# The mask of a local attention as four 64x64 matmuls, with other order lists and banks

**Trace summary.** The page is one execution under the profiler, slowest core; times in us unless marked ns, Lnnn a source line. Parts: engine busy times, 40 slices in busy tenths (PEclk is TensorE's granted clock), DMA queues, the critical chain, the costliest instruction groups (busy, mean ns, idle before and its releaser), DMA issues.

```text
span 248.6 us, 6899 instructions; the slowest of 8 cores (246.6 to 248.6 us)
## 1 busy us (share of the span) xinstructions
PE 216.1 (87%) x2422; PEld 154.7 (62%) x2422; DVE 187.0 (75%) x480; ACT 179.6 (72%) x426; POOL 146.9 (59%) x245
## 2 busy tenths in 40 slices
PE   0767889769999999998898999999998998999780
PEld 0334636345778776575686775776876866878570
DVE  1689698999578869899457999576876687775562
ACT  2258457877786788666999866999678599996630
POOL 6466985789959221899930699940532728832232
PEclk9999999979999999999999999999999999999996
DMA  6569000200003000131100112000020010200001
GB/s 139 166 188 325 36 3 0 64 4 0 3 10 79 3 3 0 40 71 24 23 4 21 24 43 67 4 1 3 3 47 21 21 24 0 48 3 21 0 17 48
DMA packets 5553, 9.95 MB, mean 40 GB/s; under 512 B 912, under 2 KB 2192, under 8 KB 5520
## 3 DMA queue, kind: packets, MB, share of 16 engines
q1 hardware_dynamic: 5088, 8.89, 13.2%
q10 hardware_dynamic: 432, 0.62, 1.0%
HBM read 5.26 MB, written 0.52 MB: 23 GB/s over the span
## 4 chain that ended last, share of the span: by engine, by line
PE 47%; DVE 16%; POOL 14%; ACT 12%; issue 7%; DMA 1%; POOLq 0%; DVEq 0%; ACTq 0%
PE psum L676 7%; PE psum L789 5%; POOL qk_rows L1382 5%; PE psum L802 4%; POOL qk_rows L1386 4%; PE psum L734 4%; PE psum L717 4%; PE psum L753 4%; ACT probs L926 3%; PE psum L705 3%; PE psum L625 3%; PE psum L688 3%; PE psum L745 2%; DVE s_low L1179 1%; DMA x_in<-in_x 1%
## 5 line engine op out<-in xcount | busy, mean ns | idle before, releaser
L1382 POOL TENSOR_TENSOR qk_rows<-qk_rows,qk_tmp 128x512 f32<-128x512 f32 x32 | 40.7, 1272 | 1.9 <-DVE qk_tmp L1168 1.9
L926 ACT ACTIVATE probs<-psum,s_low 128x128 f32<-128x128 f32 x128 | 34.7, 388 | 1.1 <-DVE s_low L1179 0.9
L1386 POOL TENSOR_TENSOR qk_rows<-qk_rows,qk_rnorm 128x512 f32<-128x512 f32 x32 | 33.6, 1049 | 2.5
L676 PE MATMUL psum<-wqkv_sb,h_cols 128*128 128x512 f16 x144 | 33.8, 379 | 0.8 <-DVE h_cols L1141 0.5
L1367 POOL TENSOR_TENSOR qk_step<-qk_guess 128x16 f32<-128x16 f32 x16 | 3.5, 216 | 38.9 <-ACT qk_guess L891 38.9
L881 ACT ACTIVATE qk_sq<-psum 128x512 f32<-128x512 f32 x32 | 18.4, 604 | 8.2 <-PE psum L676 7.9
L676 PEld LDWEIGHTS psum<-wqkv_sb,h_cols 128*128 128x128 f16 x144 | 13.1, 98 | 16.6 <-issue 2.4
L1165 DVE TENSOR_TENSOR qk_rows<-psum,rope 128x512 f32<-128x512 f32 x32 | 21.9, 684 | 2.0 <-POOL qk_rows L1386 1.8
L1150 DVE TENSOR_REDUCE qk_sum<-qk_sq 128x16 f32<-128x1024 f32 x16 | 19.4, 1212 | 4.8 <-ACT qk_sq L881 4.8
L1179 DVE TENSOR_REDUCE s_low<-psum 128x8 f32<-128x1024 f32 x16 | 19.5, 1219 | 3.9 <-PE psum L705 3.7
L1168 DVE TENSOR_TENSOR qk_tmp<-psum,rope 128x512 f32<-128x512 f32 x32 | 21.8, 681 | 0.0
(11 more groups left out here) (171 smaller groups left out, 539.1 us busy)
## 6 DMA issues: line engine op xcount, KB each, us to landing
v_even<-v_rows SPq DMA_DIRECT2D x28, 130.0 KB, 2.3
qk_rows<-in_wqkv SPq DMA_DIRECT2D x1, 768.0 KB, 5.6
k_cols<-in_wqkv SPq DMA_DIRECT2D x1, 768.0 KB, 8.7
x_in<-in_x SPq DMA_DIRECT2D x4, 128.0 KB, 5.3
probs<-in_constants SPq DMA_DIRECT2D x1, 512.0 KB, 9.6
wo_sb<-in_wo SPq DMA_DIRECT2D x1, 512.0 KB, 9.6
out<-x_in SPq DMA_DIRECT2D x4, 128.0 KB, 1.7
w_sb<-in_w SPq DMA_DIRECT2D x1, 384.0 KB, 11.4
```

What stands on the lines that cost most here:

```text
L676: mm = pe.matmul(to[:, :], h_cols[st.l][:, x_half, st.j * P:(st.j + 1) * P], wqkv_sb[:, st.l, w_half, w * INNER:(w + 1) * INNER], start=(n ...
L926: act.activation(probs[st.l][:, n, :], bank[b[half]][:, c * P:(c + 1) * P], ACT.Exp, bias=s_low[st.l][:, a, n:n + 1]).then_inc(act_p.of(st ...
L1382: pool.tensor_tensor(rows(w), rows(w), qk_tmp[l][:, w, :], ALU.add).then_inc(pool_qk.of(st), 1)
L1386: pool.tensor_tensor(heads64(rows(w)), heads64(rows(w)), qk_rnorm[l][:, a, w * HEADS:(w + 1) * HEADS].unsqueeze(2).to_broadcast([P, HEADS, ...
```

**Timings so far.**

- time, median of 3 runs: 253.74 us (252.91 to 254.12)
- the profiled execution: 250.65 us, span of its slowest core 248.6 us
- spans of the 8 cores: 246.6 to 248.6 us
- granted TensorE clock, mean of a core: 0.976 to 0.995
- TensorE matmuls busy: 216.1 us, 87% of the span
- VectorE / ScalarE / GpSimd busy: 75% / 72% / 59%
- chain of waits that ended last: TensorE 47%, VectorE 16%, GpSimd 14%, ScalarE 12%
- mask matmuls (line 698): 32, 10.0 us busy, mean 396 ns
- score matmuls (line 705): 512, 18.5 us busy

**Task.**

```python
def local_attention(q, k, v):            # 8 heads of 64, windows of 64
    bq = q.reshape(b, h, w, WINDOW, d) * QK_SCALE
    bk, bv = (look_around(bk), look_around(bv))      # the window before and its own: 128 keys
    sim = jnp.einsum('bhwid,bhwjd->bhwij', bq, bk)
    mask = (i < j) | (i > j + WINDOW) | (j == -1)
    sim = jnp.where(mask, -jnp.finfo(sim.dtype).max, sim)
    attn = jax.nn.softmax(sim, axis=-1)
    return jnp.einsum('bhwij,bhwjd->bhwid', attn, bv)
...
x = x + _layernorm(_L0_attn_ref(_layernorm(x), Wq, Wk, Wv, Wo))   # linear attention, 16 heads of 8
x = x + _layernorm(_L0_ffn_ref(_layernorm(x), ...))               # two layers: local attention, then gated MLP
```

**Patch.** The mask is laid by four matmuls, each with a 64x64 block of the identity as weights: the window (`w`) chooses the output partitions, the half of the heads (`half`) the rows of weights and mask, and the bank. The mask for the first window of an item now fills all rows of its table, and is chosen by the window's number `2 * j + w` where the tile's number chose it before. The lists of all five engines and the banks of nearly all steps differ. Two of the lists, GpSimd's whole and the beginning of TensorE's:

```diff
     later = np.tile(np.concatenate([before, own], 1), (2, 1))
     first = later.copy()
-    first[:WIN, :WIN] = MASKED
+    first[:, :WIN] = MASKED
     put("masks", np.stack([first, later], 1))
...
                     pe.wait_ge(*act_qk.at(st))
-                    for half in range(2):
-                        pe.matmul(pair_of(to[half][:, :]), ident_h[:, :],
-                                  mask_h[:, min(j, 1), :].unsqueeze(1).to_broadcast([P, PAIRS, P]), start=True, stop=False,
-                                  skip_group_check=True)
+                    for w in range(2):
+                        for half in range(2):
+                            rows = slice(half * WIN, (half + 1) * WIN)
+                            pe.matmul(pair_of(to[half][w * WIN:(w + 1) * WIN, :]), ident_h[rows, rows],
+                                      mask_h[rows, min(2 * j + w, 1), :].unsqueeze(1).to_broadcast([WIN, PAIRS, P]),
+                                      start=True, stop=False, skip_group_check=True)
                     for c in range(PAIRS):
...
     "tensor": """
-        yt:000@5 aqkv:000@0 yt:010@5 aqkv:010@7 aqkv:020@3 cu:000@5 yt:001@4 aqkv:030@1 at:000 cu:010@3 as:000@6420
-        at:010 cu:020@7 ao:000@6 yt:011@1 as:010@5024 at:020 aqkv:001@3 ao:010@5 awo:000@4 cu:030@3 as:020@5217 at:030
+        yt:000@6 aqkv:000@5 yt:010@1 aqkv:010@0 aqkv:020@5 cu:000@3 yt:001@2 aqkv:030@2 at:000 cu:010@6 as:000@4750
+        at:010 cu:020@3 ao:000@0 aqkv:001@7 as:010@2416 at:020 ao:010@5 yt:011@4 awo:000@2 cu:030@6 aqkv:011@7
...
     "gpsimd": """
-        r_in:000 r_in:010 r_in:001 ar:000 slots:000 ar:010 slots:010 aq:000 ar:020 future:000 r_in:011 aq:010
-        tables:100 slots:020 ar:030 aq:020 lower:000 r_attn:000 ar:001 aq:030 add_mid:000 tables:000 slots:030
-        r_mid:000 slots:001 masks:000 aq:001 ar:011 slots:011 ar:021 r_attn:010 add_mid:010 norms:000 normalize:000
-        r_mid:010 norms:010 aq:011 normalize:010 lower:100 slots:021 ar:031 norms:020 normalize:020 norms:030
-        normalize:030 r_attn:001 aq:021 shx:000 add_mid:001 r_ffn:000 aq:031 r_mid:001 slots:031 norms:001
-        normalize:001 norms:100 normalize:100 norms:011 shx:010 normalize:011 norms:110 r_ffn:010 r_attn:011
-        normalize:110 add_mid:011 r_mid:011 norms:120 normalize:120 norms:021 normalize:021 shx:001 norms:130
-        normalize:130 r_ffn:001 norms:031 normalize:031 shx:100 r_ffn:100 norms:101 normalize:101 shx:011 norms:111
-        r_ffn:011 shx:110 normalize:111 r_ffn:110 norms:121 normalize:121 norms:131 normalize:131 r_out:000 shx:101
-        r_ffn:101 add_out:000 r_out:010 shx:111 r_ffn:111 r_out:001 add_out:010 add_out:001 r_out:011 add_out:011
+        r_in:000 r_in:010 slots:000 ar:000 r_in:001 ar:010 future:000 aq:000 ar:020 r_in:011 aq:010 slots:010
+        tables:000 slots:020 ar:030 aq:020 lower:000 r_attn:000 aq:030 add_mid:000 ar:001 ar:011 slots:030 r_mid:000
+        masks:000 aq:001 r_attn:010 slots:001 add_mid:010 aq:011 slots:011 norms:000 normalize:000 r_mid:010 norms:010
+        normalize:010 slots:021 tables:100 ar:021 norms:020 normalize:020 ar:031 norms:030 normalize:030 r_attn:001
+        aq:021 add_mid:001 shx:000 r_ffn:000 r_mid:001 slots:031 aq:031 lower:100 norms:001 normalize:001 norms:100
+        normalize:100 shx:010 norms:011 normalize:011 r_ffn:010 norms:110 r_attn:011 add_mid:011 normalize:110
+        r_mid:011 norms:120 normalize:120 norms:021 normalize:021 norms:130 normalize:130 shx:001 r_ffn:001 norms:031
+        normalize:031 shx:100 norms:101 normalize:101 r_ffn:100 norms:111 shx:011 r_ffn:011 shx:110 normalize:111
+        r_ffn:110 norms:121 normalize:121 norms:131 normalize:131 shx:101 r_ffn:101 r_out:000 r_out:010 add_out:000
+        shx:111 add_out:010 r_ffn:111 r_out:001 add_out:001 r_out:011 add_out:011
```

More of the change, by code:

```diff
@@ L126 @@
     "tensor": """
-        yt:000@5 aqkv:000@0 yt:010@5 aqkv:010@7 aqkv:020@3 cu:000@5 yt:001@4 aqkv:030@1 at:000 cu:010@3 as:000@6420
-        at:010 cu:020@7 ao:000@6 yt:011@1 as:010@5024 at:020 aqkv:001@3 ao:010@5 awo:000@4 cu:030@3 as:020@5217 at:030
-        aqkv:011@6 aqkv:021@5 as:030@3240 ao:020@6 cu:001@7 h:000@1 ao:030@3 at:001 awo:010@0 qkv:000@542 qkv:010@130
-        aqkv:031@7 cu:011@2 as:001@6045 qkt:000@65 h:010@4 s:000@56 at:011 qkv:020@310 ao:001@2 qkt:010@74 as:011@6215
-        s:010@34 pt:000@61 ao:011@7 o:000@56 qkv:030@127 ot:000@6 pt:010@35 wo:000@4 qkt:020@65 o:010@34 s:020@56
@@ new lines @@
+        at:010 cu:020@3 ao:000@0 aqkv:001@7 as:010@2416 at:020 ao:010@5 yt:011@4 awo:000@2 cu:030@6 aqkv:011@7
+        as:020@5413 at:030 aqkv:021@0 as:030@1236 ao:020@5 cu:001@3 h:000@7 ao:030@2 awo:010@5 cu:011@6 qkv:000@174
+        at:001 aqkv:031@5 at:011 qkv:010@724 as:001@3501 qkt:000@50 ao:001@3 h:010@5 s:000@12 qkv:020@407 qkt:010@65
+        as:011@3126 s:010@45 pt:000@06 o:000@01 qkv:030@623 pt:010@01 ao:011@4 ot:000@7 o:010@01 qkt:020@25 wo:000@6
+        s:020@01 awo:001@7 ot:010@2 cu:021@4 wo:010@5 qkt:030@02 sh:000@6 at:021 pt:020@72 s:030@01 as:021@4732
@@ new lines @@
+        o:020@56 cu:031@4 h2t:000@0 pt:030@76 ot:020@5 h:001@2 w1:000@31 o:030@67 w1:010@50 at:031 w1:020@26
+        qkv:001@371 w2:000@2 as:031@4015 h:100@6 wo:020@2 ot:030@7 qkv:100@215 ao:021@3 qkv:011@405 wo:030@6 ao:031@1
+        qkv:110@263 qkt:100@51 sh:010@7 s:100@01 qkt:001@27 s:001@45 pt:100@01 h2t:010@3 awo:011@0 o:100@12 qkt:011@46
+        w1:030@07 pt:001@36 w1:040@14 w1:050@25 s:011@01 w2:010@3 o:001@45 ot:100@2 qkt:110@70 h:110@3 h:011@6
+        ot:001@5 s:110@01 qkv:120@475 qkv:021@263 pt:110@10 wo:100@7 pt:011@41 wo:001@3 o:011@45 qkv:130@206 o:110@45
@@ new lines @@
+        qkt:120@01 ot:011@6 qkv:031@320 wo:011@7 s:120@45 qkt:021@67 sh:001@0 ot:110@1 s:021@67 qkt:130@04 pt:120@15
+        wo:110@2 h2t:001@4 sh:100@1 pt:021@60 s:130@23 w1:001@46 w1:011@75 w1:021@10 qkt:031@47 w2:001@0 s:031@56
+        h:101@7 o:120@01 o:021@23 qkv:101@547 pt:130@62 ot:021@1 ot:120@0 pt:031@63 o:130@12 o:031@67 qkv:111@503
+        wo:021@2 ot:031@3 ot:130@6 qkt:101@72 wo:120@1 wo:031@7 s:101@23 h2t:100@5 sh:011@4 wo:130@4 pt:101@20
+        h2t:011@2 o:101@34 sh:110@0 w1:031@21 w1:041@65 w1:051@47 w1:100@12 w2:011@5 w1:110@34 h:111@6 w1:120@72
@@ L147 @@
+        qkt:111@01 qkv:121@657 s:111@01 h2t:110@3 qkv:131@342 pt:111@16 ot:101@5 o:111@01 wo:101@5 w1:130@70
+        qkt:121@65 w1:140@14 ot:111@7 s:121@56 wo:111@0 w2:100@4 w1:150@07 qkt:131@13 sh:101@5 pt:121@16 s:131@23
+        o:121@56 w2:110@1 ot:121@5 pt:131@26 o:131@34 wo:121@1 ot:131@7 h2t:101@2 wo:131@3 sh:111@6 w1:101@74
+        w1:111@03 w1:121@60 h2t:111@6 w2:101@5 w1:131@74 w1:141@65 w1:151@37 w2:111@0
     """,
     "vector": """
-        ln_in:000 norm_in:000 ln_in:010 norm_in:010 ln_in:001 arope:000 norm_in:001 phi:000 arope:010 den:000
@@ L150 @@
[L150 to L164, removed]
@@ L165 @@
-        max:131 gate:150 norm_out:000 o:121 w2:110 ln_out:010 o:131 wo:121 norm_ffn:101 wo:131 h2t:101 sh:111
-        ln_ffn:111 gate:101 gate:111 norm_ffn:111 gate:121 norm_out:010 h2t:111 w2:101 ln_out:001 gate:131 gate:141
+        ln_in:000 norm_in:000 ln_in:010 norm_in:010 ln_in:001 arope:000 phi:000 norm_in:001 arope:010 den:000
+        ln_in:011 phi:010 arope:020 qslot:000 den:010 phi:020 arope:030 mask:000 qslot:010 norm_in:011 den:020
+        mask:010 phi:030 arope:001 qslot:020 ln_attn:000 den:030 norm_attn:000 arope:011 ln_mid:000 qslot:030 mask:020
@@ new lines @@
+        phi:001 norm_mid:000 mask:030 phi:011 den:001 arope:021 h:000 ln_attn:010 den:011 norm_attn:010 ss:000
+        rope:000 arope:031 qslot:001 ss:010 ln_mid:010 mask:001 norm_mid:010 rope:010 h:010 max:000 qslot:011 ss:020
+        rope:020 mask:011 max:010 o:000 ss:030 rope:030 o:010 wo:000 phi:021 max:020 ln_attn:001 den:021 wo:010
+        norm_attn:001 phi:031 sh:000 qslot:021 ln_mid:001 ln_ffn:000 max:030 mask:021 norm_ffn:000 norm_mid:001 o:020
+        h2t:000 den:031 h:001 o:030 gate:000 gate:010 gate:020 qslot:031 ss:001 w2:000 rope:001 h:100 wo:020 mask:031
@@ new lines @@
+        ss:100 rope:100 wo:030 ss:011 rope:011 rope:110 sh:010 max:100 ln_ffn:010 ss:110 norm_ffn:010 max:001
+        ln_attn:011 o:100 h2t:010 norm_attn:011 gate:030 gate:040 gate:050 ln_mid:011 max:011 w2:010 norm_mid:011
+        o:001 h:110 max:110 h:011 ss:120 rope:120 ss:021 rope:021 o:011 wo:100 rope:130 wo:001 ss:130 o:110 ss:031
+        wo:011 max:120 sh:001 rope:031 ln_ffn:001 max:021 norm_ffn:001 wo:110 h2t:001 sh:100 gate:001 gate:011
+        gate:021 max:130 w2:001 max:031 h:101 o:021 o:120 ss:101 rope:101 o:130 o:031 ss:111 wo:021 ln_ffn:100
@@ new lines @@
+        rope:111 wo:120 norm_ffn:100 wo:031 max:101 sh:011 h2t:100 ln_ffn:011 norm_ffn:011 wo:130 h2t:011 o:101 sh:110
+        gate:031 gate:041 gate:051 ln_ffn:110 w2:011 gate:100 h:111 gate:110 gate:120 norm_ffn:110 ss:121 max:111
+        rope:121 h2t:110 ss:131 o:111 wo:101 rope:131 gate:130 gate:140 max:121 wo:111 w2:100 ln_out:000 sh:101
```

(28 more changed lines are left out.)

**Effect.** Faster: a run takes 1.6% less time than it did.

The kernel after takes 248.34 us (median of 5 runs, 247.84 to 248.74), the one before 253.74 us. Their ratio is 0.984, 95% interval 0.981 to 0.987, which on 253.74 us is 4.1 us faster (3.2 to 4.9). Ratios and intervals leave out slow executions, in which the cores of one die have a lower granted clock; here that is one of the kernel before, of 266.96 us. The difference of the medians is larger, 5.4 us; I go by the ratio. A second comparison on another occasion gave 0.987 (0.984 to 0.990), or 3.3 us on 251.83 us.

The account below looks back on a forecast made before the run. TensorE was taken to bound the stretch from 75 to 225 us; two thirds of 3.4 us saved on masks, 2.3 us, plus nothing for lists and banks, gave 251.3 us, range 248.3 to 254.6 us.

Parts of the forecast that it names:

- The quarters overlap as the scores do: Mask matmuls of a score step: four on 64x64 quarters run about 3.4 deep, like the 32 scores at 32 ns each.
- 0.31 us for four quarters, 0.21 us saved a step, 3.4 us in all: TensorE's masks ahead of the scores: four take 0.31 us, saving 0.21 us a step, 3.4 us over 16 steps.
- Two thirds of it show, 2.3 us: Over the 16 score steps, two thirds of the 3.4 us saved on TensorE were counted as gain, 2.3 us.
- GpSimd's rotations lead a few steps: A few of the 16 score steps lie in stretches led by GpSimd's rotations, so only two thirds was counted.
- The lists count for nothing but width: New lists and banks on all engines: small gains and losses of either sign, put at nothing except width in the range.
- The way to slower, a normalization held up behind 4.6 us of weight work: Late first normalization on GpSimd idles TensorE twice for about 2 us, ending near 255.5 us; slower by over 0.5%: 0.15.

**Why the prediction was right in its direction, and which term was mis-sized.**

The forecast was 251.3 us, 2.4 us faster, with a range from 248.3 us. (2.3 us off 253.74 us would be 251.4 us.) It came out at 248.34 us, by the ratio 4.1 us faster (0.984): right in direction and in how the mask matmuls overlap, wrong in what the rest of the change gives. It lies inside the range by only 0.04 us. On another occasion, where the kernel before took 251.83 us, the change gave 3.3 us.

The main cause: four 64x64 mask matmuls run side by side where two 128x128 ones stood, and free some 4.6 us of TensorE time over 16 score steps. The other order lists (the fixed order in which each engine runs its steps) and PSUM banks both save something of their own and let more of that time through. With the four mask matmuls ("quarters") alone the kernel was 1.1 us faster (ratio 0.9958), with the lists and banks alone 1.3 us (0.9950), with both 3.3 us (0.987) in the same comparison. Neither half is the change. In the timelines, counted from the second score step on, the quarters give 1.0 us in the old lists and 2.25 us in the new ones; that extra 1.2 us exists only where both are there. By the ratios alone (product 0.991, both 0.987) that surplus is not clear of the intervals.

Point by point:

- *The quarters overlap as the scores do.* Right. The first score matmul starts 0.24 us after the first mask matmul, against 0.52 us. The Trainium skill, in "TensorEngine Tiling (Array Packing)", Tiling Modes, lists 64x64 as four independent tiles; the trace agrees: four matmuls of 512 columns take 0.24 us, and one on the full array 0.22 us.
- *0.31 us for four quarters, 0.21 us saved a step, 3.4 us in all.* Too small. The forecast halved the 0.52 us ahead of the scores into 0.26 us a mask matmul; it was 0.22 us for each, as a second pair showed, and a handover of 0.09 us between full array and quarters. The quarters take 0.24 us. In 10 of the 16 steps the handover was only moved from behind the mask to ahead of it, and the step saves 0.25 us: from the start of the two transposes ahead of a mask to the start of the step behind the scores, 1.78 us became 1.53 us. In the 6 others nothing is added ahead and it saves 0.34 to 0.36 us. That is some 4.6 us in all.
- *Two thirds of it show, 2.3 us.* The 2.3 us was hit (between the medians 250.74 us with the lists alone and 248.48 us with both), but by luck: half of some 4.5 us came through, where the sum had two thirds of 3.4 us. In the old lists, from which the share was read, only about 1 of 4.6 us came through. The argument was that TensorE is busy for 23 to 24 us of 25, so what is saved comes back almost whole. In the old lists it did not. At the first scores of the second layer TensorE got to its masks sooner and then waited 1.12 us instead of 0.42 us for the exponentials, because these waited for VectorE's maxima behind a list without a gap; the stretch took 4.80 us, as against 4.79 us before. Over the whole kernel from the second score step on, TensorE's waits grew from 8.5 to 11.5 us. The counterpart: with each pair of mask matmuls issued twice, 7.0 us of TensorE time added there cost 4.6 us.
- *GpSimd's rotations lead a few steps.* It was on the chain, but it was not what held the time: with 24 us of its work left out and the old masks, the kernel was not clearly faster (0.9976, interval 0.9942 to 1.0010). With it left out, the quarters gave 1.5 us in the timelines and not 1.0, so it accounts for a small part of what was lost. The waits point to VectorE's and ScalarE's places in the order for the rest (of 3.0 us more of waiting, 1.9 us is for ScalarE); that was not tried by a run.
- *The lists count for nothing but width.* This is the step that failed, the mis-sized term of the sum. They gave 1.3 us alone, and made the quarters worth some 1.2 us more. With the old masks the new lists put TensorE on 61% of the chain, where it had 47%, and that is where a shorter mask pays. What they give alone may have a part that the sum had no term for: in the profiled execution of the kernel before, five of eight cores run near 54 us at a lower granted clock (a mean of 0.67 to 0.83 from 48 to 58 us), and their first score step takes 2.2 to 2.9 us in place of 1.56 us; with the new lists all eight cores have 1.00 there. How much of the 1.3 us this is, no run tells.
- *The way to slower, a normalization held up behind 4.6 us of weight work.* It did not happen; at the 255.5 us put on it, it would have lain outside the stated range, which ends at 254.6 us. GpSimd's work on the second layer's weights went from 59.4 us to 91.2 us, and the next step behind it waited 1.69 us for ScalarE.

The Trainium skill says, in the same page, Key Properties, that changing the tiling mode drains TensorE. The trace agrees, with 0.09 us: it stood between mask and scores before, and stands between the last full-array matmul and the mask now, in the steps where TensorE goes from one to the other at once.

What stays open: which of the five lists, or the banks, carries the gain; they were only exchanged together.

**What to carry to other kernels.**

An engine that is 95% busy in a stretch is not yet the one that sets its time. With fixed orders on all engines, what a faster step gives depended here on the places of the other engines' steps: look at the wait behind the step (here 0.42 us for the exponentials) and at the list that feeds it, and count as slack only what is idle there. Price a shortened step with and without the new order; here the two were worth more together than apart. When small matmuls share the array, measure from the step ahead to the step behind, as the handover between layouts may only move, and do it at every step: one step gave 0.25 us, others 0.35 us. And look at the granted clock of every core, stretch by stretch, before a gain is put down to the order of work.

**What the runs showed of the hardware that I had not expected.**

- Going from 128x128 to 64x64 matmuls costs 0.09 us (0.31 against 0.22 us from two transposes to the first mask; 0.52 us for two masks against 0.44 us for a second pair that follows a first). Behind matmuls of 128*64 nothing was added (0.15 us to the mask on both sides).
- Four 64x64 matmuls of 512 columns bf16 take 0.24 us to the start of the next quarter-array step, one 128x128 of 512 columns 0.22 us: the overlap is almost complete, where the scores of 128 columns f32 run 3.4 to 3.6 deep (32 in 1.03 to 0.97 us, against 0.109 us each on the full array).
- In one order, 7.0 us of TensorE time added cost 4.6 us, while 4.6 us taken away at the same place gave 1.1 us.
- Near 54 us the granted clock of some cores falls to its lower level with one order of work and of none with another: mean 0.67 to 0.83 from 48 to 58 us on five of eight cores before, 1.00 on all eight with the new lists. On core 1 TensorE had been busy for 0.66 us of the 2 us from 50 to 52 us; core 2, with the same 0.66 us, kept 1.00.
